# A message stage whose edge attributes are turned before they are masked

**Profiler page.** One profiled execution on the slowest core, in us unless ns is written; L12 is line 12 of the kernel. 1 busy time (PEld: TensorE's weight loads), 2 busy tenths in 40 slices (PEclk: granted clock), 3 DMA queues, 4 the chain that ended last, 5 costly groups with the idle time before them and its releaser, 6 DMA issues. The chain is left out here.

```text
span 6084.1 us, 111691 instructions
## 1 busy us (share of the span) xinstructions
PE 4453.2 (73%) x32521; PEld 3318.5 (55%) x32521; DVE 4046.6 (67%) x7309; ACT 1154.9 (19%) x3217; POOL 3108.5 (51%) x3249
## 2 busy tenths in 40 slices
PE   3777777777777767769979677777766767777676
PEld 2455555555555555569967454555544545555454
DVE  7777777787878875658866455555555555555554
ACT  0222222222222222210002011111111111111111
POOL 0466666666666666630002555555555555555553
PEclk7787787878878777789989777777777777777777
DMA  4333333333333333359953222222222222222221
GB/s 141 87 97 98 97 98 98 97 98 97 97 97 97 98 97 97 97 178 302 303 179 98 61 57 58 56 56 56 58 58 59 57 58 59 58 55 56 58 57 39
DMA packets 602396, 572.30 MB, mean 94 GB/s; under 512 B 183060, under 2 KB 491412, under 8 KB 602308
## 3 DMA queue, kind: packets, MB, share of 16 engines
q0 software_dynamic: 150528, 258.71, 15.6%
q1 hardware_dynamic: 414772, 227.28, 14.8%
q10 hardware_dynamic: 37008, 85.28, 4.3%
HBM read 412.44 MB, written 158.52 MB: 94 GB/s over the span
## 5 line engine op out<-in xcount | busy, mean ns | idle before, releaser
L2305 POOL DMA_INDIRECT q_fg<-f,q_index x1568 | 1541.4, 983 | 1135.1 <-issue 497.1
L1026 POOL DMA_INDIRECT messages<-stage,place x1568 | 1511.8, 964 | 986.1 <-ACT stage L1237 498.3
L1328 PEld LDWEIGHTS ps_m<-by_attr,turned 128*128 128x128 f32 x6272 | 1089.8, 224 | 291.2 <-issue 253.2
L1328 PE MATMUL ps_m<-by_attr,turned 128*128 128x160 f32 x6272 | 1199.4, 351 | 29.7 <-issue 21.7
L2542 PE MATMUL q_ps_m<-q_prod,q_onehot_sh 128*32 128x160 f32 x12544 | 824.2, 371 | 442.1 <-DVE q_sums L2367 231.4
L2367 DVE SCALAR_TENSOR_TENSOR q_sums<-q_ps_m,split_q,q_sums 128x161 f32 x784 | 301.8, 385 | 1108.7 <-issue 1046.0
L2542 PEld LDWEIGHTS q_ps_m<-q_prod,q_onehot_sh 128*32 128x32 f32 x12544 | 483.7, 131 | 712.6 <-issue 393.8
L1298 PE MATMUL ps_y<-w_xy,xt 32*128 32x256 f32 (+3 forms) x1176 | 475.4, 701 | 501.5 <-ACT by_node L1212 265.7
L2529 PE MATMUL q_ps_w<-q_wfc,q_hidden 64*128 64x192 f32 x3136 | 579.9, 431 | 203.2 <-issue 191.4
L1237 ACT COPY stage<-ps_m 128x320 f32<-128x320 f32 x784 | 337.2, 435 | 1750.2 <-PE ps_m L1328 818.0
L2529 PEld LDWEIGHTS q_ps_w<-q_wfc,q_hidden 64*128 64x128 f32 x3136 | 370.2, 237 | 334.8 <-issue 296.5
(11 more groups left out here) (245 smaller groups left out, 4238.9 us busy)
## 6 DMA issues: line engine op xcount, KB each, us to landing
nat<-in_edge_attr SPq DMA_DIRECT2D x392, 256.0 KB
rows_in<-messages ACTq DMA_DIRECT2D x208, 324.0 KB, 3.5
rows_in<-messages SPq DMA_DIRECT2D x208, 324.0 KB, 3.4
messages<-stage,place POOLq DMA_INDIRECT x1568
q_fg<-f,q_index POOLq DMA_INDIRECT x1568
messages<-zeros ACTq DMA_DIRECT2D x49, 324.0 KB, 2.2
q_a<-in_edge_attr SPq DMA_DIRECT2D x196, 64.0 KB
xw<-in_x SPq DMA_DIRECT2D x98, 80.0 KB
```

Source lines behind the costliest of these rows:

```text
L1026: nc.gpsimd.indirect_dma_start(out=msgs, out_offset=bass.IndirectOffsetOnAxis(ap=place[:, r, k:k + 1], axis=0), in_=stage[:, r, k, :], in_ ...
L1328: last = nc.tensor.matmul(ps_m[g % BANKS][:, k % 2 * D0:k % 2 * D0 + D0], turned[:, r, half, k * P:(k + 1) * P], by_attr[:, r, k, :, half] ...
L2305: nc.gpsimd.indirect_dma_start(out=fg[:, i, place_of(v), :], out_offset=None, in_=f_tab, in_offset=bass.IndirectOffsetOnAxis(ap=index[:, i ...
```

**Old kernel.**

- median time of three runs: 6068.54 us
- the profiled execution: its own time, its span: 6086.0 us, 6084.1 us
- granted TensorE clock, mean of the span: 0.798
- busy in the span: PE, DVE, ACT, POOL: 73%, 67%, 19%, 51%
- busy from 600 to 2400 us (71 epochs, 25.35 us each): PE, DVE, ACT, POOL: 1324.65, 1416.32, 522.99, 1098.25 us
- DMA share and rate from 600 to 2400 us: 0.37, 97 GB/s
- `fill_i`, which the zero fills wait for, is written: at 70.97 us, in 0.18 us
- DMA rate from 100 to 140 us, during the zero fills: 303 to 319 GB/s

**Computes.**

```python
def fctp_messages(x, e, W1, W2, W3, W4):
    xs, xv = _split(x, 64, 32)                       # x: 160 numbers of a node
    es, ev = _split(e, 8, 8)                         # e: 32 attributes of an edge
    s1 = jnp.einsum('ea,eb,abc->ec', xs, es, W1) * (1.0 / np.sqrt(64 * 8))
    s2 = jnp.einsum('eai,ebi,abc->ec', xv, ev, W2) * (1.0 / (np.sqrt(3.0) * np.sqrt(32 * 8)))
    v1 = jnp.einsum('ea,ebi,abc->eci', xs, ev, W3) * (1.0 / np.sqrt(64 * 8))
    v2 = jnp.einsum('eai,eb,abc->eci', xv, es, W4) * (1.0 / np.sqrt(32 * 8))
    return jnp.concatenate([(s1 + s2) * 2 ** -0.5, ((v1 + v2) * 2 ** -0.5).reshape(len(x), -1)], axis=-1)

row, col = (edge_index[0], edge_index[1])            # src, dst; 200000 edges, sorted by dst; 6250 nodes
tp = fctp_messages(node_features[col], edge_attr_tensor, W1, W2, W3, W4)
agg = jax.ops.segment_sum(tp @ Wm + bm, row, num_segments=N_NODES)
```

**Patch.** The node numbers are cast to bytes (`rel8`), written to DRAM, and for each epoch read back as one row of 2048 bytes into all 128 partitions (`rel_b`, 256 KB). VectorE transposes the raw attributes once (`nat_t`) and then masks that result twice, straight into `turned`; the copy of the node numbers to PSUM goes, and so do the 13 blocks of `rel` transposes on TensorE with their ScalarE copies. The next attributes are loaded once the transpose is done, the next node numbers once both maskings of the epoch that used that buffer are done. The 49 zero fills are issued by SyncE and ScalarE in turn. Weights, constants, first attributes, first nodes and first node numbers are loaded in the prologue, the memset of `stage` is done there, and the memset of `by_node` is done in two halves, for which only ScalarE's `keep_a` waits.

```diff
@@ prologue
+            rel_flat = nc.dram_tensor("edge_rel", (TILES * P,), mybir.dt.uint8, kind="Internal").ap()
+            rel_b = sb("rel_b", [P, 2, EP * P], mybir.dt.uint8)
...
+            def load_rel(sp, n, r):
+                of_epoch = rel_flat[bass.ds(n * EP * P, EP * P)].rearrange("(o b) -> o b", o=1)
+                sp.dma_start(rel_b[:, r, :], of_epoch.broadcast_to([P, EP * P])).then_inc(s_rel_b[r], 16)
+
+            def load_attributes(sp, n):
+                for q in range(4):
+                    sp.dma_start(nat[32 * q:32 * q + 32, :, :], attributes[:, bass.ds(n * EP, EP), :]).then_inc(s_nat, 16)
+
+            def fill(engine, k):
+                row = engine.value_load(fill_i[0:1, k:k + 1], min_val=0, max_val=(GROUPS_MAX - 1) * GROUP_ROWS)
+                engine.dma_start(msgs[bass.ds(row, GROUP_ROWS), :].rearrange("(p j) w -> p (j w)", p=P), zeros[:, :]).then_inc(s_filled, 16)
@@ prologue, sync
+                        load_attributes(sp, 0)
...
+                            sp.dma_start(tile, dram).then_inc(s_w, 16)
...
+                        sp.wait_ge(s_rel8, 1)
+                        sp.dma_start(rel_flat[0:FULL * P * P].rearrange("(b p e) -> p b e", p=P, e=P), rel8[:, 0:FULL, :]).then_inc(s_rel_out, 16)
+                        sp.dma_start(rel_flat[FULL * P * P:].rearrange("(p e) -> p e", e=P), rel8[0:REST, FULL, :]).then_inc(s_rel_out, 16)
+                        sp.wait_ge(s_base, 3)
+                        for r in range(2):
+                            load_nodes(sp, r, r)
+                        sp.wait_ge(s_rel_out, 32)
+                        for r in range(2):
+                            load_rel(sp, r, r)
+                        sp.wait_ge(s_ends, 1)
+                        sp.wait_ge(s_made, 16 * 9)
+                        for k in range(0, SRC_BUCKETS, 2):
+                            fill(sp, k)
@@ prologue, gpsimd
                         nc.gpsimd.memset(zeros[:, :], 0.0).then_inc(s_made, 16)
+                        nc.gpsimd.memset(stage[:, :, :, :], 1.0)
@@ prologue, scalar
+                        act.wait_ge(s_rel, 3)
+                        nc.scalar.copy(rel8[:, :, :], rel[:, :, :]).then_inc(s_rel8, 1)
                         act.wait_ge(s_local_ps, 1)
...
-                        for b in range(BLOCKS):
-                            act.wait_ge(s_rel_ps, b + 1)
-                            rows = P if b < FULL else REST
-                            nc.scalar.copy(rel_t[:, b * P:b * P + rows, :].rearrange("p t j -> p j t"), ps_rel[:, b % 2, :, 0:rows]).then_inc(s_rel_t, 1)
...
-                        for k in range(SRC_BUCKETS):
-                            row = act.value_load(fill_i[0:1, k:k + 1], min_val=0, max_val=(GROUPS_MAX - 1) * GROUP_ROWS)
-                            act.dma_start(msgs[bass.ds(row, GROUP_ROWS), :].rearrange("(p j) w -> p (j w)", p=P), zeros[:, :]).then_inc(s_filled, 16)
+                        for k in range(1, SRC_BUCKETS, 2):
+                            fill(act, k)
@@ prologue, tensor
-                        for b in range(BLOCKS):
...
-                            for j in range(4):
-                                for q in range(4):
-                                    last = nc.tensor.matmul(ps_rel[32 * q:32 * q + 32, b % 2, j, 0:rows], rel[0:rows, b, 32 * j:32 * j + 32], ident[0:rows, 0:rows],
-                                                            start=True, stop=True, tile_position=(0, 32 * q))
-                            last.then_inc(s_rel_ps, 1)
@@ message stage, sync
-                                sp.wait_ge(s_mask, t * 4 + 2 * r)
-                                load_attributes(t, r)
+                                load_nodes(sp, t * 2 + r, r)
+                                sp.wait_ge(s_nat_t, t * 2 + r)
+                                load_attributes(sp, t * 2 + r)
+                                sp.wait_ge(s_mask, t * 4 + 2 * r - 2)
+                                sp.sem_inc(s_begun, 1)
+                                load_rel(sp, t * 2 + r, r)
@@ message stage, gpsimd
-                        nc.gpsimd.memset(by_node[:, :, :, :], 0.0).then_inc(s_set, 16)
-                        nc.gpsimd.memset(stage[:, :, :, :], 1.0).then_inc(s_set, 16)
+                        for r in range(2):
+                            nc.gpsimd.memset(by_node[:, r, :, :], 0.0).then_inc(s_blank_y, 1)
@@ message stage, vector, masks(t, r)
                             dve.wait_ge(s_nat, n * 64 + 64)
                             if not first:
+                                dve.wait_ge(s_mask, n * 2)
+                            nc.vector.transpose(nat_t[:, :, :].rearrange("p t e -> p (t e)"), nat[:, :, :].rearrange("p t w -> p (t w)")).then_inc(s_nat_t, 1)
+                            dve.wait_ge(s_rel_b[r], t * 16 + 16)
+                            if not first:
                                 dve.wait_ge(s_msg, n * PAIRS0)
-                            if not first:
-                                dve.wait_ge(s_mask, n * 2)
-                            nc.vector.tensor_copy(ps_rel, rel_t[:, bass.ds(n * EP, EP), :].rearrange("p t j -> p (t j)")).then_inc(s_at, 1)
-                            dve.wait_ge(s_at, n + 1)
-                            at = ps_rel.unsqueeze(2).broadcast_to([P, EP * 4, 32])
+                            dve.wait_ge(s_nat_t, n + 1)
                             for half in range(2):
-                                if not first or half:
-                                    dve.wait_ge(s_turn, n * 2 + half)
-                                nc.vector.scalar_tensor_tensor(masked[:, :, :], at, quarter[:, half:half + 1], nat[:, :, :].rearrange("p t (j w) -> p (t j) w", w=32),
+                                nc.vector.scalar_tensor_tensor(turned[:, r, half, :], rel_b[:, r, :], quarter[:, half:half + 1], nat_t[:, :, :].rearrange("p t e -> p (t e)"),
                                                                ALU.is_equal, ALU.mult).then_inc(s_mask, 1)
-                                dve.wait_ge(s_mask, n * 2 + (half + 1))
-                                nc.vector.transpose(turned[:, r, half, :], masked[:, :, :].rearrange("p t w -> p (t w)")).then_inc(s_turn, 1)
```

More of the change, by code:

```diff
@@ L630, in gnn_kernel @@
             C = load_rank_constants(nc, ctx, sem, A, ident, ident16, iota, True)
-            rel_t = sb("rel_t", [P, TILES, 4], mybir.dt.uint8)
+            rel_flat = nc.dram_tensor("edge_rel", (TILES * P,), mybir.dt.uint8, kind="Internal").ap()
+            rel_b = sb("rel_b", [P, 2, EP * P], mybir.dt.uint8)
             pos_f = sb("pos_f", [P, TILES])
@@ L638, in gnn_kernel, with load_nodes @@
             zeros = sb("zeros", [P, GROUP_ROWS // P * MSG])
-            s_filled = sem("filled")
+            xw = sb("xw", [P, 2, D0])
+            w_xy = sb("w_xy", [P, 768])
+            w_z = sb("w_z", [NV, 768])
+            nat = sb("nat", [P, EP, 4 * 32])
+            node_no = sb("node_no", [P, 1])
+            row_no = sb("row_no", [P, 1])
+            quarter = sb("quarter", [P, 2])
+            pad_place = sb("pad_place", [P, PAD_TILES])
+            stage = sb("stage", [P, 2, EP, MSG])
+            s_filled = sem("filled")
+            s_w, s_set, s_nat = sem("w"), sem("set"), sem("nat")
+            s_xw = [sem(f"xw{r}") for r in range(2)]
+            s_rel_b = [sem(f"rel_b{r}") for r in range(2)]
+            attributes = A["edge_attr_32"].rearrange("p t w -> (p t) w").rearrange("(t i j) w -> i t (j w)", i=32, j=4)
+            def load_nodes(sp, n, r):
+                row = sp.value_load(base_i[0:1, bass.ds(n, 1)], min_val=0, max_val=NODE_ROWS - P)
+                sp.dma_start(xw[:, r, :], A["x"][bass.ds(row, P), :]).then_inc(s_xw[r], 16)
+            def load_rel(sp, n, r):
[7 more added lines that the diff above has]
+                engine.dma_start(msgs[bass.ds(row, GROUP_ROWS), :].rearrange("(p j) w -> p (j w)", p=P), zeros[:, :]).then_inc(s_filled, 16)
             with ExitStack() as pro:
@@ L653, in gnn_kernel @@
                 rel = sb("rel", [P, BLOCKS, P])
+                rel8 = sb("rel8", [P, BLOCKS, P], mybir.dt.uint8)
                 first = sb("first", [P, BLOCKS])
@@ L676, in gnn_kernel @@
                 ps_x = ps("ps_x", [P, 4, 512])
-                ps_rel = ps("ps_rel", [P, 2, 4, P])
                 ps_n = ps("ps_n", [P, 512])
@@ L682, in gnn_kernel @@
                 s_bucket_ps, s_local_ps, s_bucket, s_local = (sem(n) for n in ("bucket_ps", "local_ps", "bucket", "local"))
-                s_rel, s_rel_ps, s_rel_t, s_bad, s_bad_ps, s_order = (sem(n) for n in ("rel", "rel_ps", "rel_t", "bad", "bad_ps", "order"))
+                s_rel, s_rel8, s_rel_out, s_bad, s_bad_ps, s_order = (sem(n) for n in ("rel", "rel8", "rel_out", "bad", "bad_ps", "order"))
                 s_base, s_neg, s_far, s_neg_ps, s_neg_at = (sem(n) for n in ("base", "neg", "far", "neg_ps", "neg_at"))
@@ L702, in _ @@
```

(59 more changed lines are left out.)

**Forecast.** It took TensorE's waits for ScalarE's copies, with ScalarE's "remote" stops behind them, to bound the steady epochs, not VectorE. About 28 us at the join plus 5 us in the first epochs gave 6068.5 - 33 = 6035 us, range 5955 to 6100.

**Effect.** Change in run time: +0.49%.

The changed kernel takes 6097.48 us (median of 11 runs, 6082.99 to 6114.97), beside 6068.54 us for the kernel before in the same comparison. The ratio is 1.0049, with a 95% interval of 1.0036 to 1.0062: slower by 29 us.

What follows compares the result with a forecast made beforehand.

Steps and rivals of the forecast that it cites:

- The join of prologue and message stage: Where the prologue meets the message stage: zero fills end earlier, VectorE starts at once instead of idling 28.5 us; saves about 28 us.
- VectorE is beside the path: Steady message epochs: one transpose and one copy less, 2.5 us an epoch, only lengthen VectorE's idle time; counted as zero.
- The 5 us hoped for in the first epochs: First message epochs, before TensorE has fallen behind: the work removed from VectorE saves about 5 us there.
- The steady epochs: Message epochs after the first ones: VectorE isn't the limit, TensorE waits for ScalarE's copies; no change in time counted.
- ScalarE's stops: ScalarE's waits put down to "remote" in the message stage, 6.4 us an epoch, which the change doesn't obviously touch.
- The strongest way to slower: Message epochs: 256 KB read-back lengthens ScalarE's stops by 1.6 us each, about 6190 us; slower by over 0.2% had chance 0.20.
- The sum: Whole kernel: about 28 us at the join and 5 us in the first epochs, about 33 us saved.

**Why the prediction was wrong.**

The main cause of the measured outcome (6097.48 us after, 6068.54 before): the maskings, the VectorE instructions that compare node numbers and multiply with attributes, used to read the node numbers from PSUM and the attributes from SBUF; the change made them read both from SBUF. This lengthened every epoch of the message stage: 2519.4 us from the first to the last message matmul, 2444.4 before, 75 us over 98 epochs, more than the 28 us won at its start. With both tensors in SBUF, GpSimd's scatters begun under a masking are held up as well, to 1.9 to 3.0 us instead of 0.96 us. That the place of the tensors is the cause is shown both ways: with the changed kernel's second tensor put into PSUM the kernel took 0.9935 of the kernel before (6109.77 beside 6147.56 us), where the changed kernel as it is took 1.0065; and the kernel before with its 64 node numbers per partition in SBUF instead of PSUM, and nothing else changed, took 1.0062 (6187.31 beside 6147.56 us). That the lost time comes by way of the held-up scatters is not shown: the two appeared and went together in every run, but GpSimd work added in other ways cost nothing.

Point by point:

- **The join of prologue and message stage, 28 us saved: right.** The prediction had the zero fills start as soon as their input is there, at 71 us, and VectorE start without its 28.5 us of waiting. VectorE began the stage at 128.79 us instead of 156.93. The fills, issued by two queues from 71.9 us on, were all issued by 116.3 us.
- **VectorE is beside the path, so its saved 2.5 us an epoch count as zero: right.** Its idle time before the masking work rose from 304.2 to 527.7 us of 1800 us. With the second tensor put back into PSUM the changed kernel's stage took 2477.7 us, no less than the 2472.3 us that the kernel before, with some GpSimd work added, took on the same chip. The 5 us hoped for in the first epochs can't be told from the rest.
- **The steady epochs, put at no change: this is the step that failed.** The prediction said of ScalarE's stops, the waits behind which TensorE stands, that the change "doesn't obviously touch" them, and so had no term for a longer epoch. The epoch grew by 0.8 us, 75 us in all. ScalarE's stops put down to "remote" rose from 457.1 to 597.6 us of 1800 us, though with its waits for TensorE's messages they rose only from 1049.9 to 1078.4 us, again 0.8 us an epoch. A masking costs VectorE the same as before (2351 and 2349 ns); the prediction didn't ask what its new operands do beyond VectorE. The diff had it: the node numbers came from `ps_at` in PSUM and now come from `rel_b` in SBUF, and 139 of the 142 scatters begun under such a masking were long, against none of 228 before.
- **The strongest way to slower, read-back traffic in ScalarE's stops, with 6190 us: the right side by the wrong cause.** With 16 KB read back instead of 256 KB the changed kernel took 1.0089 of the kernel before, not less than with all of it.
- **The sum:** -33 us was forecast. The start gave -28, and the stage should have been as long as before, but it was 75 us longer. On another chip the place of the second tensor alone was worth 67 us of the changed kernel's stage (2544.5 us with both tensors in SBUF and a small read-back, 2477.7 us with one in PSUM). With the operand's effect taken away, the kernel was 38 us faster than the kernel before, close to the forecast. The sizes don't add up to the last microsecond: in the kernel before the same move cost 40 us, in the changed one 1.3%, some 79 us, and why is open.

The measured 6097.48 us lie just inside the range, at its upper end, by luck: the side was wrong, and the mechanism that took the time there is not in the prediction.

How the place of the tensors becomes time of the epoch is open. It isn't GpSimd's amount of work: 3.1 us an epoch of other work on GpSimd, in small pieces, left the kernel before at 0.9974, and three memsets in one lump, 2.2 us an epoch, at 0.9984, where the maskings hold the scatters up by 2.4 us. It isn't the buffer that the scatters read either: ScalarE, the only other engine that waits for them, stood idle for 1.8 us in sum before its first copy into it, over all 98 epochs, in the kernel before and in the changed one. Nor is it TensorE's clock: the mean granted clock of the stage was 0.80 before and 0.78 after, but 0.80 as well in the kernel before with both tensors in SBUF, which was slower all the same. What the trace shows of ScalarE's waits stands below.

**What to carry to other kernels.**

When a VectorE instruction runs beside GpSimd's indirect DMAs, look at where its inputs lie: with two in SBUF every scatter begun more than 0.1 us behind its start took 1.3 to 3.1 us instead of 0.96 us, with one in PSUM and one in SBUF none did. A trade that takes work off an engine with slack isn't free if it changes that: here the place of one input was worth about 1% of the kernel. Compare the mean of every group in the trace, also of those that the diff doesn't name, and add up a wait's labels before you take the growth of one for a loss. An early start and a slower steady state should be measured apart, since here 28 us won hid part of what 98 epochs lost.

**What the runs showed of the hardware.**

**ScalarE often waits for matmuls that are done by the profile's modelled ends.** The timelines of the changed kernel by engine, from 1300 to 1400 us, first ScalarE:

```profile
1336.87 0.46 ACT L1244 COPY stage<-ps_m 128x320 f32<-128x320 f32 x1
1345.90 0.43 ACT L1244 COPY stage<-ps_m 128x320 f32<-128x320 f32 x1 [8.57 <-remote]
```

TensorE's matmuls, which the copy at 1345.90 waits for:

```profile
1338.11 2.52 PE L1335 MATMUL ps_m<-by_attr,turned 128*128 128x160 f32 x16
```

and GpSimd:

```profile
1341.94 0.96 POOL L1038 DMA_INDIRECT messages<-stage,place  x1 [0.31 <-issue]
1343.20 0.96 POOL L1038 DMA_INDIRECT messages<-stage,place  x1 [0.30 <-issue]
1347.14 0.96 POOL L1038 DMA_INDIRECT messages<-stage,place  x1 [2.97 <-ACT stage L1244]
```

The copy waits for nothing but these matmuls. By the profile's modelled ends they are done by 1340.63 us, but the semaphore's own record has two increments at 1345.87 and 1345.97 us, 1.7 us behind the end of GpSimd's last scatter. The record of increments isn't complete, and the trace doesn't tell whether the matmuls ended later than modelled or their signal came late.

Counted from 600 to 2400 us are the intervals of over 1 us in which a message copy still waits though its matmuls are done and ScalarE is free. There are 136 in the kernel before, 8.2 us an epoch in sum, and 98 in the changed one, 8.8 us; with both tensors in SBUF the kernel before has 9.8 us, and the changed one with the PSUM operand 8.4 us. What grows most are the long ones, over 4 us, about one an epoch: 5.7 us an epoch before and 7.7 us after, 8.7 us in the kernel before with both tensors in SBUF, 4.9 us in the changed one with the PSUM operand. Some 70% of the intervals end when GpSimd has stood still for 0.5 us or more, before and after, though it does so in only 18% and 12% of the time; but 22% and 16% end while a scatter is running. That GpSimd's pauses end them is therefore only argued, all the more since GpSimd in its turn waits for ScalarE's copies. No run was made on it.

**The zero fills ran faster from two queues than from one.** With ScalarE's queue alone the zero fills ran at 303 to 319 GB/s (100 to 140 us); with SyncE's and ScalarE's together, from 80 to 110 us, the windows of the changed kernel have:

```profile
80.00:90.00 10.00, 0.00 (x0) 0.00 (x0) 10.00 (x38) 0.00 (x0) 0.00 (x0) 1.00 1.00 382
90.00:100.00 10.00, 0.00 (x0) 0.00 (x0) 10.00 (x40) 0.00 (x0) 0.00 (x0) 1.00 1.03 388
```

The last three columns are the granted clock, the DMA share and GB/s: the share is at 1.0 where it was about 0.8. No run changes the number of queues alone, so that the second queue is the cause is argued from these two stretches only.
